# A decoder layer on one core: order of the expert and down products of the last two chunks

**Trace summary.** How to read it: one execution, slowest core, us unless ns; L and a number is a source line. 1 busy time by engine, 2 the same in 40 slices (tenths; PEclk the granted TensorE clock), 3 DMA queues, 4 the chain that set the end, 5 groups by cost and what they waited for, 6 DMA issues and landing times.

```text
span 206.7 us, 5997 instructions
## 1 busy us (share of the span) xinstructions
PE 198.4 (96%) x2417; PEld 188.4 (91%) x2417; DVE 161.3 (78%) x407; ACT 134.7 (65%) x268; POOL 86.5 (42%) x174
## 2 busy tenths in 40 slices
PE   7799998999999999999999999999999999999992
PEld 5598788999999899999998999999989999999992
DVE  1879599679679797998794993744899999997764
ACT  3557847757857858579578564246897977556440
POOL 3495864091081081363010010104789466663420
PEclk9999999999999999999999999999999999999999
DMA  5977594111211212211211100000000011020112
GB/s 182 382 250 199 161 343 111 32 42 35 44 32 35 46 37 46 59 21 35 54 32 36 45 3 0 3 0 0 3 2 0 0 54 51 14 92 0 55 51 101
DMA packets 14204, 13.89 MB, mean 67 GB/s; under 512 B 1888, under 2 KB 12768, under 8 KB 14048
## 3 DMA queue, kind: packets, MB, share of 16 engines
q1 hardware_dynamic: 13888, 13.39, 22.4%
q10 hardware_dynamic: 288, 0.12, 0.3%
HBM read 7.34 MB, written 2.10 MB: 46 GB/s over the span
## 4 chain that ended last, share of the span: by engine, by line
PE 84%; DVE 8%; ACT 3%; DMA 2%; issue 1%; DVEq 1%; SPq 0%; ACTq 0%
PE g_bank L1206 16%; PE g_bank L1192 11%; PE u_bank L1192 8%; PE u_bank L1178 6%; PE u_bank L1240 6%; PE c_bank L1206 4%; PE c_bank L1288 4%; PE o_bank L1255 4%; PE g_bank L1255 4%; PE u_bank L1231 3%; PE u_bank L1206 3%; PE g_bank L1275 2%; DVE probs L815 2%; DVE rowmax L813 2%; PE o_bank L1206 2%; DMA wqkv_raw<-in_w_qkv_dram 2%
## 5 line engine op out<-in xcount | busy, mean ns | idle before, releaser
L300 POOL TENSOR_TENSOR ve<-mv,ln_eps 128x2 f32<-128x2 f32 x16 | 3.1, 195 | 78.5 <-DVE mv L790 78.5
L493 ACT ACTIVATE probs<-probs 128x512 f32<-128x512 f32 x32 | 20.2, 630 | 17.2 <-DVE probs L815 16.7
L815 DVE TENSOR_TENSOR probs<-u_bank,rowmax 128x512 f32<-128x512 f32 x32 | 22.1, 692 | 1.1
L813 DVE TENSOR_REDUCE rowmax<-u_bank 128x8 f32<-128x512 f32 x32 | 21.6, 676 | 0.9 <-PE u_bank L1231 0.9
L501 ACT ACTIVATE probsT<-u_bank 128x512 f32<-128x512 f32 x32 | 18.5, 596 | 4.7 <-PE u_bank L1240 4.7
L1240 PE MATMUL u_bank<-first_sb,probs 128*128 128x128 f32 x128 | 18.7, 275 | 1.2 <-ACT probs L493 1.2
L1240 PEld LDWEIGHTS u_bank<-first_sb,probs 128*128 128x128 f32 x128 | 14.4, 141 | 2.2 <-ACT probs L493 1.8
L787 DVE BATCH_NORM_STATS2 bn<-x_all 128x6 f32<-128x256 f32 x32 | 12.0, 417 | 4.8 <-DMA x_all<-in_x_dram 4.5
L497 ACT ACTIVATE u_bank<-mask_full 128x512 f32<-128x512 f32 x28 | 15.2, 614 | 0.0
L391 POOL TENSOR_TENSOR x_all<-x_all,wqkv_raw 128x512 f32<-128x512 f32 x7 | 9.3, 1336 | 11.5 <-DVE x_all L955 6.7
L1192 PE MATMUL g_bank<-hT_hi,wqkv_hi 128*128 128x256 f32 x64 | 11.5, 301 | 0.4 <-ACT hT_hi L470 0.3
(11 more groups left out here) (284 smaller groups left out, 615.6 us busy)
## 6 DMA issues: line engine op xcount, KB each, us to landing
v_pairs<-v_tok SPq DMA_DIRECT2D x32, 68.0 KB, 2.2
v_all<-in_ctx_dram SPq DMA_DIRECT2D x1, 2048.0 KB, 9.9
k_two<-kT SPq DMA_DIRECT2D x56, 32.0 KB, 2.0
out_dram<-x_all SPq DMA_DIRECT2D x7, 256.0 KB, 2.1
x_all<-in_x_dram SPq DMA_DIRECT2D x1, 1280.0 KB, 10.0
w_raw<-in_weights_dram SPq DMA_DIRECT2D x1, 1032.0 KB, 6.1
x_all<-in_x_dram SPq DMA_DIRECT2D x3, 256.0 KB, 4.7
wqkv_raw<-in_w_qkv_dram SPq DMA_DIRECT2D x3, 256.0 KB, 4.1
```

Source lines behind the costliest of these rows:

```text
L493: act.activation(p[:, :, :, :], p[:, :, :, :], ACT.Exp, scale=ATT_SCALE).then_inc(exp_sb, 1)
L813: dve.tensor_reduce(rowmax[:, j, :], bank, AX_X, ALU.max).then_inc(max_sb, 1)
L815: dve.tensor_tensor(probs[j][:, :, :, :].rearrange("p u h k -> p (u h) k"), bank, rowmax[:, j, :].unsqueeze(2).broadcast_to([P, TPC * KT * ...
```

**Old kernel.**

- time, median of 3 runs: 208.52 us (208.39 to 208.57)
- profiled execution: 208.48 us, span 206.7 us
- granted clock of TensorE over the span: 0.998
- PE busy: 198.4 us (96%), 2417 matmuls
- PEld (weight loads) busy: 188.4 us (91%)
- DVE busy: 161.3 us (78%)
- ACT busy: 134.7 us (65%)
- POOL busy: 86.5 us (42%)
- chain that ended last: PE 84%, DVE 8%, ACT 3%, DMA 2%
- output stores: 7 of 256 KB, then 2 of 128 KB

**Task.**

```python
x = x + attention(layernorm(x))            # windowed, 16 heads
x = x + cross_attention(layernorm(x), ctx) # retention with group norm and gate
h = layernorm(x)                           # x: 16 x 128 x 256, float32
logits = h @ W_gate.T                      # 8 experts
rw = softmax(top_k(logits, 2))
shared_out = relu(h @ W_up.T) @ W_down.T
moe_out = sum(rw) * (h @ W_expert)
x = x + shared_out + moe_out
```

**Patch.** TensorE: chunk 7's turn goes ahead of chunk 6's expert product; chunk 7's expert product follows it, into two other banks (`g_bank[1]`, `u_bank[2]`), ahead of chunk 7's up product and chunk 6's down product; chunk 7's down product is made sequence by sequence, into two banks (`c_bank`, `u_bank[3]`). ScalarE no longer scales chunk 6's experts and GpSimd no longer adds them: VectorE adds the experts of both chunks from PSUM, and adds chunk 6's down product after that, and chunk 7's as two instructions of 128x256. Chunk 6's store waits for that down addition.

```diff
--- before.py
+++ after.py
@@ -209,7 +209,7 @@
         x2nT_hi, x2nT_lo, uT_hi, uT_lo = map(sem, "x2nT_hi x2nT_lo uT_hi uT_lo".split())
         top_sb, ld_sb, es_sb, ed_sb, ei_sb, rw_sb, moe_sb, dn_sb, out_sb = map(
             sem, "top_sb ld_sb es_sb ed_sb ei_sb rw_sb moe_sb dn_sb out_sb".split())
-        last_sb, st_out = map(sem, "last_sb st_out".split())
+        em_sb, last_sb, st_out = map(sem, "em_sb last_sb st_out".split())
 
         mask_ps, mask_full_sb, mask_laid = map(sem, "mask_ps mask_full_sb mask_laid".split())
 
@@ -279,7 +279,10 @@
                 spread_keys(c)
                 spread_values(c)
             for c in range(NC - 1):
-                sp.wait_ge(out_sb, c + 1)
+                if c < NC - 2:
+                    sp.wait_ge(out_sb, c + 1)
+                else:
+                    sp.wait_ge(dn_sb, c + 1)
                 sp.dma_start(out_dram[:, c], tiles(x_all[:, c, :])).then_inc(st_out, 16)
             for t in range(TPC):
                 sp.wait_ge(last_sb, t + 1)
@@ -457,9 +460,6 @@
             pool.wait_ge(dn_sb, 6)
             pool.wait_ge(moe_sb, 12)
             add_moe(5)
-            pool.wait_ge(dn_sb, 7)
-            pool.wait_ge(moe_sb, 14)
-            add_moe(6)
 
         @block.scalar
         def _(act):
@@ -768,17 +768,14 @@
             moe_out(5, (u_bank[1], g_bank[0]))
             act.wait_ge(up_ps, 7)
             u_hi(6, u_bank[0])
+            act.wait_ge(x2nT_ps, 8)
+            copy_out(u_bank[3], x2nT[1][0], x2nT_hi)
             act.wait_ge(ld_sb, 7)
             exp_out(6)
-            act.wait_ge(x2nT_ps, 8)
-            copy_out(u_bank[3], x2nT[1][0], x2nT_hi)
-            act.wait_ge(rw_sb, 7)
-            act.wait_ge(out_sb, 6)
-            moe_out(6, (u_bank[1], g_bank[0]))
+            act.wait_ge(ld_sb, 8)
+            exp_out(7)
             act.wait_ge(up_ps, 8)
             u_hi(7, u_bank[0])
-            act.wait_ge(ld_sb, 8)
-            exp_out(7)
 
         @block.vector
         def _(dve):
@@ -957,8 +954,13 @@
             def add_experts(c, banks):
                 for t, bank in enumerate(banks):
                     xt = x_all[:, c, t * D:(t + 1) * D]
-                    dve.scalar_tensor_tensor(out=xt, in0=bank[:, 0:D], scalar=rw[c % 2][:, t:t + 1], in1=xt,
-                                             op0=ALU.mult, op1=ALU.add).then_inc(last_sb, 1)
+                    last = dve.scalar_tensor_tensor(out=xt, in0=bank[:, 0:D], scalar=rw[c % 2][:, t:t + 1], in1=xt,
+                                                    op0=ALU.mult, op1=ALU.add)
+                last.then_inc(em_sb, 1)
+
+            def add_last_down(t, bank):
+                xt = x_all[:, NC - 1, t * D:(t + 1) * D]
+                dve.tensor_tensor(xt, bank[:, 0:D], xt, ALU.add).then_inc(last_sb, 1)
 
             def values_out(c, bank):
                 dve.tensor_copy(v_all[:, c, :, :], halves(bank)).then_inc(vd_sb, 1)
@@ -1150,24 +1152,29 @@
             x2n_out(7, 1, x2nd_sb)
             dve.wait_ge(uT_hi, 7)
             u_lo(6, u_bank[0])
+            dve.wait_ge(x2nT_hi, 8)
+            lo_of(u_bank[3], x2nT[1], x2nT_lo)
             dve.wait_ge(ex_ps, 7)
             route(6, (u_bank[1], g_bank[0]))
             dve.wait_ge(es_sb, 7)
             weigh(6)
-            dve.wait_ge(x2nT_hi, 8)
-            lo_of(u_bank[3], x2nT[1], x2nT_lo)
-            dve.wait_ge(dn_ps, 7)
-            add_down(6, o_bank)
+            dve.wait_ge(rw_sb, 7)
+            add_experts(6, (u_bank[1], g_bank[0]))
+            dve.wait_ge(ex_ps, 8)
+            route(7, (g_bank[1], u_bank[2]))
+            dve.wait_ge(es_sb, 8)
+            weigh(7)
             dve.wait_ge(uT_hi, 8)
             u_lo(7, u_bank[0])
-            dve.wait_ge(ex_ps, 8)
-            route(7, (u_bank[1], g_bank[0]))
-            dve.wait_ge(es_sb, 8)
-            weigh(7)
-            dve.wait_ge(dn_ps, 8)
-            add_down(7, c_bank)
-            dve.wait_ge(dn_sb, 8)
-            add_experts(7, (u_bank[1], g_bank[0]))
+            dve.wait_ge(rw_sb, 8)
+            add_experts(7, (g_bank[1], u_bank[2]))
+            dve.wait_ge(dn_ps, 7)
+            dve.wait_ge(em_sb, 1)
+            add_down(6, o_bank)
+            dve.wait_ge(em_sb, 2)
+            for t, bank in enumerate((c_bank, u_bank[3])):
+                dve.wait_ge(dn_ps, NC + t)
+                add_last_down(t, bank)
 
         @block.tensor
         def _(pe):
@@ -1196,12 +1203,13 @@
                 if f == KT - 1:
                     last.then_inc(done, 1)
 
-            def tokens(banks, srcT, w, width, col, done, lo=None):
+            def tokens(banks, srcT, w, width, col, done, lo=None, of=range(TPC)):
 
                 for sn, wn in ((0, 0), (0, 1), (1, 0)):
                     if sn == 1 and lo is not None:
                         pe.wait_ge(*lo)
-                    for t, (bank, at) in enumerate(banks):
+                    for t in of:
+                        bank, at = banks[t]
                         for k in range(KT):
                             last = pe.matmul(bank[:, at:at + width], srcT[sn][:, k, t * P:(t + 1) * P],
                                              w[wn][:, k, col:col + width], start=(at == sn == wn == k == 0),
@@ -1535,18 +1543,20 @@
             tokens(both(c_bank), uT[1], wdn, D, 0, dn_ps, (uT_lo, 6))
             pe.wait_ge(x2nT_hi, 7)
             features(u_bank[0], wup, 0, x2nT[0], up_ps, (x2nT_lo, 7))
+            pe.wait_ge(x2nd_sb, 3)
+            pe.wait_ge(x2n0_sb, 8)
+            turn(u_bank[3], x2n[1], x2nT_ps)
             pe.wait_ge(moe_sb, 12)
             tokens([(u_bank[1], 0), (g_bank[0], 0)], x2nT[0], wex, D + E, 0, ex_ps)
-            pe.wait_ge(x2nd_sb, 3)
-            turn(u_bank[3], x2n[1], x2nT_ps)
-            pe.wait_ge(uT_hi, 7)
-            tokens(both(o_bank), uT[0], wdn, D, 0, dn_ps, (uT_lo, 7))
             pe.wait_ge(x2nT_hi, 8)
-            features(u_bank[0], wup, 0, x2nT[1], up_ps, (x2nT_lo, 8))
-            pe.wait_ge(moe_sb, 14)
-            tokens([(u_bank[1], 0), (g_bank[0], 0)], x2nT[1], wex, D + E, 0, ex_ps)
+            tokens([(g_bank[1], 0), (u_bank[2], 0)], x2nT[1], wex, D + E, 0, ex_ps, (x2nT_lo, 8))
+            pe.wait_ge(uT_lo, 7)
+            features(u_bank[0], wup, 0, x2nT[1], up_ps)
+            tokens(both(o_bank), uT[0], wdn, D, 0, dn_ps)
+            pe.wait_ge(dn_sb, 6)
             pe.wait_ge(uT_hi, 8)
-            tokens(both(c_bank), uT[1], wdn, D, 0, dn_ps, (uT_lo, 8))
+            for t in range(TPC):
+                tokens([(c_bank, 0), (u_bank[3], 0)], uT[1], wdn, D, 0, dn_ps, (uT_lo, 8), of=(t,))
 
 
 # ---- launch: one core; inputs and outputs as the reference has them ----
```

**Predicted.** After the change VectorE was taken as the chain, ending at 203.8 instead of 204.46; with the stores behind it the last landing was near 205.8 instead of 206.3, a net gain of 0.5 us: 208.0 us, range 207.7 to 208.5.

**After the run.**

| | before | after |
|---|---|---|
| time, median (lowest to highest), 14 runs each | 208.54 us (208.39 to 208.57) | 208.09 us (207.97 to 208.42) |
| span of the profiled execution | 206.7 us | 206.2 us |
| PE busy / matmuls | 198.4 us / 2417 | 198.6 us / 2417 |
| DVE, ACT, POOL busy | 161.3, 134.7, 86.5 us | 163.1, 133.8, 85.6 us |

What follows compares the result with a forecast made beforehand.

Steps and rivals of the forecast that it cites:

- TensorE ends where it did: End of TensorE's work: every matmul kept and only reordered, so TensorE ends near 202.8 again, chunk 7's inputs being there in time.
- Before, VectorE waits for the last down product: Old tail: VectorE waits for that product, adds it in 0.69 us, then two expert halves of 0.48, ending at 204.46.
- VectorE becomes a serial chain: VectorE from chunk 6's weights at 198.6: experts, routing, low half, experts, down and two adds in series, ending at 203.8, 0.65 us earlier.
- Chunk 6's store starts near 203.1: Output stores: chunk 6's 256 KB goes just ahead of the last two, issued 0.41 apart, the last near 203.9 instead of 204.5.
- Chunk 6's store, now just ahead, costs the last landing 0.3 us: Last landing: 128 KB more in the queue costs about 0.3 us (2.1 against 1.8), so near 205.8 instead of 206.3.
- The strongest way to the other side (209.1 us): Final stores: chunk 6's store holds the last ones back by its whole 2.1 us landing, 209.1 us; slower given chance 0.1.

**Why the prediction was right in its cause and off in some terms.**

The forecast was 208.0 us, and 208.09 was measured. The main cause of the gain of 0.45 us is that the two expert additions of chunk 7 no longer stand behind the last down product. With the tail of chunk 7 put back (down product added first, whole, experts behind it), and with TensorE's new order and chunk 6's experts on VectorE kept, the kernel took 208.60 us beside 208.50 for the kernel before. Chunk 6's store even left early there (202.19), so that it did not slow the last two. That 208.0 came so close is in part luck, as one step of the sum was added up wrong.

- *TensorE ends where it did, since its matmuls are only reordered.* Right: 202.83 us against 202.81, without a stall. The low half of u for chunk 7 was ready at 201.50 (forecast 201.6) and first used at 201.71.
- *Before, VectorE waits for the last down product.* This step was misread. VectorE wrote chunk 7's weights until 202.90 us (0.35 us from 202.55), while the product ended at 202.81, so the weights were a second path of the same length. The forecast did not suffer, since the change moves the weights ahead as well. The weights alone bring nothing: in the kernel with the tail put back they were ready at 200.94, VectorE then stood idle for 0.80 us, and the time was 208.60 us.
- *VectorE becomes a serial chain and ends at 203.8 instead of 204.46.* The mechanism held, the size was off: it ended at 203.54, and the forecast's own terms add up to 203.9. The weights of chunk 7 came at 200.90, just as summed (198.6 + 0.88 + 1.47 = 200.95). The terms behind that were each taken too long: from 200.90 the chain took 2.64 us, where the sum had 2.94 (low half 0.52 instead of 0.65, experts 0.78 instead of 0.88, down product of chunk 6 0.60 instead of 0.65, last two additions 0.74 instead of 0.76). An instruction starts before the one ahead of it has ended: the low half lasts 0.68 us from 200.82, and the experts start at 201.42.
- *Chunk 6's store starts near 203.1, and the three stores are issued 0.41 us apart, the last near 203.9.* The mechanism held, and two sizes were off that nearly cancel. The first issue came 0.2 us sooner (202.91), as VectorE's chain was shorter. The last two stood 0.52 us apart (203.32 and 203.84), as the issue of the first of them took 0.47 us behind the large store, where it had taken 0.35. So the last issue, 0.30 us behind VectorE's end, was set by SyncE and not by VectorE. Delaying the last additions by 0.13 us, with the down product not halved, left the last issue at 203.84 and the time at 208.08 us.
- *Chunk 6's store, now just ahead, costs the last landing 0.3 us, so the last landing is near 205.8 instead of 206.3.* The price was right: the small stores landed in 2.1 us instead of 1.8. The addition was wrong: 203.9 and 2.1 make 206.0, and the gain by these terms is 0.3 us and not 0.5, or 208.2 us. The slip of 0.2 us went the right way. Measured, the last store was issued at 203.84 and landed 2.0 to 2.1 us later, near 205.9.
- *What that store costs in all.* With 256 KB stored near 196 us in its place, the last issue was at 203.65, landing was 1.8 us again and the time 207.68 us, so the whole price, landing and issue, is 0.4 us. That is nearly as much as the change gains, and it is not needed: adding chunk 6's down product ahead of chunk 7's experts lets its store leave at 202.12 instead of 202.91, and the kernel took 207.76 us.
- *The strongest way to the other side (209.1 us) was that chunk 6's store holds the last ones for its whole landing.* It did not: the stores overlapped, with the DMA engines full from 203.8 to 205.35 us and 336 to 348 GB/s in the full stretches. The Trainium skill ("DMA: Bandwidth & Descriptors", section "Where 436 GB/s comes from") puts the limit of one core's HBM transfers at about 358 GB/s; this trace comes near it from below, and no run here shows that it is what binds.

What the forecast did not see is what the other part of the change does. Moving chunk 6's experts from ScalarE and GpSimd to VectorE looks like work added to the chain that ends last. Put back so that GpSimd's addition falls at 199.56 us, it cost the whole gain (208.66 us): VectorE's tensor_scalar of 128x2, in the chain to the weights of chunk 7, took 1.27 us instead of 0.17, beside an addition of 1.29 us on GpSimd. With that addition held until the weights were written the kernel took 207.84 us, so the move to VectorE is not needed for the gain. The Trainium skill ("SBUF — State Buffer", section "Who interferes with whom") says that a tensor_scalar can enter a mode that takes both of VectorE's port pairs, one of them shared with GpSimd, and that whichever engine starts second then waits out the other's whole instruction; the two runs agree, with 1.27 us (199.60 to 200.87) beside an addition that ran from 199.56 to 200.85, and 0.17 us without one.

The halving of the last down product bought nothing that the runs can show: without it the time was 208.08 us against 208.09.

**What to carry to other kernels.**

Behind the last product keep only what needs it: everything that is ready sooner is added before it, even if that makes another engine busy to the end. Then order that engine's last work by what the output queue needs as well, since a large store that leaves just ahead of the last small ones delays both their issue and their landing (0.4 us here). And a tiny VectorE instruction in a chain can last as long as a large one that runs on GpSimd (1.27 us instead of 0.17): look for a group whose longest instruction is far above its median. Last, add up the terms of a forecast again: a slip of 0.2 us is nearly half of a gain of 0.45.

**What the runs showed of the hardware that was not expected.**

- A VectorE tensor_scalar of 128x2 elements is held by a running GpSimd tensor_tensor of 128x512 for all the rest of it. The same was in the kernel before, unseen: of eight such instructions the median is 0.169 us and the longest 1.235, at 167.45 us beside a GpSimd instruction that ran from 167.12 to 168.66. Another took 0.74 us from 175.40, and GpSimd's instruction ended at 176.13.

```profile
167.12 1.54 POOL L230 TENSOR_TENSOR wqkv_hi<-w_raw,wqkv_hi 128x512 fp32r<-128x512 f32 x1
167.45 1.24 DVE L944 TENSOR_SCALAR eden<-esec 128x2 f32<-128x2 f32 x1
```

- Not every overlap holds it. At 180.91 the same instruction took 0.16 us beside a GpSimd instruction of 128x2 recorded from 180.67, and that one took 0.88 us, where others like it took 0.69 or 0.70. VectorE instructions that read one operand from PSUM and one from SBUF were not held: 0.69 us at 200.64 beside GpSimd's addition from 200.51, as elsewhere.
- SyncE's issue of the first of the two 128 KB stores took 0.47 us right behind the issue of a 256 KB store (0.42 when it began 0.10 us after it), and 0.34 to 0.35 us without one just ahead; the second took 0.45 and 0.43 us.
